# The opening of a transformer stack: where the first weights land, which vectors load first, and how the first row tiles are normalised

## What was changed

The scale and shift of the first norm and the q, k, v bias come first among the vectors, load from ScalarE's queue, and have a transpose and a copy of their own; the other vectors are turned after the first k. The eight pieces of the q and k weights land in the eight buffers of `probs`, which nothing uses yet, and the four of v in the four of `w_raw`; all twelve are issued at once. Statistics, inverse deviation, normalisation and weight subtraction go tile by tile. On ScalarE the v splits stand ahead of the evictions of q and k.

```diff
@@ -272,12 +272,14 @@
     added_phase = [None, 0, 1, 2, 3, 4, 5]
 
     vec_at, vec_cols, vec_names = {}, 0, []
-    for name in ([n for pair in norms for n in pair] + [n for three in biases.values() for n, _ in three]
+    for name in (list(norms[0]) + [biases[0][0][0]] + [n for pair in norms for n in pair] + [n for three in biases.values() for n, _ in three]
                  + [n for n, _ in hidden_bias.values()]):
         if name not in vec_at:
             vec_at[name] = vec_cols
             vec_names.append(name)
             vec_cols += ins[name].shape[0] // P
+    first_vecs = vec_names[0:3]
+    first_cols = vec_at[vec_names[3]]
 
     ctx = ExitStack()
     with ctx:
@@ -317,7 +319,7 @@
         stats = sb("stats", [P, XIN, 6])
         moments = sb("moments", [P, XIN, 2])
         rstd = sb("rstd", [P, XIN, 2])
-        minus_half = sb("minus_half", [P, TT])
+        minus_half = sb("minus_half", [P, 1])
         rowmin = sb("rowmin", [P, ITEMS])
         rowsum = sb("rowsum", [P, ITEMS])
         rinv = sb("rinv", [P, TT * G])
@@ -326,10 +328,12 @@
         SCORE, TRANS, AV = 0, 4, 6
 
         const_done = sem("const_done")
+        first_loaded = sem("first_loaded")
         vec_loaded = sem("vec_loaded")
         vec_turned = sem("vec_turned")
         vec_done = sem("vec_done")
         w_loaded = [sem(f"w_loaded{i}") for i in range(RAW)]
+        qk_loaded = [sem(f"qk_loaded{i}") for i in range(2 * KT)]
         w_hi_done = sem("w_hi_done")
         w_lo_done = {"pool": sem("w_lo_pool"), "dve": sem("w_lo_dve")}
         bias_loaded = sem("bias_loaded")
@@ -422,12 +426,25 @@
             where, n = low_no[piece]
             engine.wait_ge(w_lo_done[where], n + 1)
 
+        def raw_of(piece):
+
+            n = piece_no[piece]
+            return probs[:, n, :] if n < 2 * KT else w_raw[:, n % RAW, :]
+
+        def raw_loaded(engine, piece):
+            n = piece_no[piece]
+            if n < 2 * KT:
+                engine.wait_ge(qk_loaded[n], 16)
+            else:
+                engine.wait_ge(w_loaded[n % RAW], 16 * (n // RAW - 2 * KT // RAW + 1))
+
         def fetch(engine, piece):
             phase, slot, kt = piece
             n = piece_no[piece]
-            if n >= RAW:
+            if n >= 2 * KT + RAW:
                 wait_low(engine, pieces[n - RAW])
-            engine.dma_start(w_raw[:, n % RAW, :], weights[phase][slot](kt)).then_inc(w_loaded[n % RAW], 16)
+            landed = qk_loaded[n] if n < 2 * KT else w_loaded[n % RAW]
+            engine.dma_start(raw_of(piece), weights[phase][slot](kt)).then_inc(landed, 16)
 
         def slot_pieces(phase, slot):
             return [(phase, slot, kt) for kt in range(KT)]
@@ -557,7 +574,7 @@
 
             for t in range(TT):
                 load_tile(("l", 0, t))
-            for name in vec_names:
+            for name in vec_names[3:]:
                 n = ins[name].shape[0] // P
                 sp.dma_start(vec_rows[vec_at[name]:vec_at[name] + n, :], ins[name].rearrange("(t p) -> t p", p=P))\
                     .then_inc(vec_loaded, 16)
@@ -586,16 +603,20 @@
                 phase, slot, kt = piece
                 n = piece_no[piece]
                 pool.wait_ge(w_hi_done, n + 1)
-                nc.gpsimd.tensor_tensor(w_lo[:, slot, kt, :], w_raw[:, n % RAW, :], w_hi[:, slot, kt, :].bitcast(f32),
+                nc.gpsimd.tensor_tensor(w_lo[:, slot, kt, :], raw_of(piece), w_hi[:, slot, kt, :].bitcast(f32),
                                         ALU.subtract).then_inc(w_lo_done["pool"], 1)
 
-            def normalise_tile(key):
+            def inverse_deviation(key):
                 n, i = ln_no[key] + 1, x_slot(key)
                 pool.wait_ge(ln_mom, n)
                 nc.gpsimd.tensor_scalar(rstd[:, i, 0:1], moments[:, i, 1:2], EPS, None, ALU.add).then_inc(ln_eps, 1)
-                pool.wait_ge(ln_eps, n - TT + 1)
+                pool.wait_ge(ln_eps, n)
                 nc.gpsimd.tensor_tensor(rstd[:, i, 1:2], rstd[:, i, 0:1], minus_half[:, 0:1], ALU.pow).then_inc(ln_rstd, 1)
-                pool.wait_ge(ln_rstd, n - TT + 1)
+
+            def normalise_tile(key):
+                n, i = ln_no[key] + 1, x_slot(key)
+                inverse_deviation(key)
+                pool.wait_ge(ln_rstd, n)
                 nc.gpsimd.tensor_scalar(xin[:, i, :], xin[:, i, :], moments[:, i, 0:1], rstd[:, i, 1:2],
                                         ALU.subtract, ALU.mult).then_inc(ln_norm, 1)
 
@@ -704,11 +725,8 @@
                     for piece in late:
                         weight_low(piece)
 
-            pool.wait_ge(ln_mom, TT)
-            nc.gpsimd.tensor_scalar(rstd[:, 0:TT, 0:1], moments[:, 0:TT, 1:2], EPS, None, ALU.add).then_inc(ln_eps, 1)
-            pool.wait_ge(ln_eps, 1)
-            nc.gpsimd.tensor_tensor(rstd[:, 0:TT, 1:2], rstd[:, 0:TT, 0:1], minus_half[:, :].unsqueeze(2), ALU.pow)\
-                .then_inc(ln_rstd, 1)
+            for t in range(TT):
+                inverse_deviation(("l", 0, t))
             for t in range(TT):
                 tile_high(("l", 0, t))
             mask_part(0, 0)
@@ -892,6 +910,8 @@
                 opening = u in OPENS and s == 0
                 amid, ends = tiles_in(u, s)
                 scores(u, s)
+                if u == 0 and s == 0:
+                    pe.wait_ge(vec_done, 2)
                 if not (u in OPENS and s < 2):
                     values(quad - 2)
                 for g in range(G):
@@ -942,8 +962,9 @@
                         tile_turn(("e", u + 1, 2 * t + 1))
 
             pe.wait_ge(const_done, 3)
-            pe.wait_ge(vec_loaded, 16 * len(vec_names))
-            nc.tensor.transpose(psum[:, AV, 0:vec_cols], vec_rows, ident[0:vec_cols, 0:vec_cols]).then_inc(vec_turned, 1)
+            pe.wait_ge(first_loaded, 16 * len(first_vecs))
+            nc.tensor.transpose(psum[:, AV, 0:first_cols], vec_rows[0:first_cols, :], ident[0:first_cols, 0:first_cols])\
+                .then_inc(vec_turned, 1)
             for t in range(TT):
                 tile_turn(("l", 0, t))
             for chain in CHAINS:
@@ -951,6 +972,11 @@
                     qk_part(("q", chain[0], 0), kt)
                 for kt in range(KT):
                     qk_part(("k", chain[0], 0), kt)
+                if chain[0] == 0:
+                    pe.wait_ge(vec_loaded, 16 * (len(vec_names) - len(first_vecs)))
+                    pe.wait_ge(vec_done, 1)
+                    nc.tensor.transpose(psum[:, AV, 0:vec_cols], vec_rows, ident[0:vec_cols, 0:vec_cols])\
+                        .then_inc(vec_turned, 1)
                 for u in chain:
                     for s in range(QUADS):
                         attention_slot(u, s)
@@ -976,7 +1002,7 @@
                 phase, slot, kt = piece
                 n = piece_no[piece]
                 dve.wait_ge(w_hi_done, n + 1)
-                nc.vector.tensor_tensor(w_lo[:, slot, kt, :], w_raw[:, n % RAW, :], w_hi[:, slot, kt, :].bitcast(f32),
+                nc.vector.tensor_tensor(w_lo[:, slot, kt, :], raw_of(piece), w_hi[:, slot, kt, :].bitcast(f32),
                                         ALU.subtract).then_inc(w_lo_done["dve"], 1)
 
             def add_residual(key):
@@ -1124,25 +1150,30 @@
                     for piece in slot_pieces(4, 2):
                         weight_low(piece)
 
-            for t in range(TT):
-                tile_stats(("l", 0, t))
-            for t in range(TT):
-                if t == 0:
-                    dve.wait_ge(ln_rstd, 1)
+            def normalise_first(t):
+                dve.wait_ge(ln_rstd, t + 1)
                 nc.vector.tensor_scalar(xin[:, t, :], xin[:, t, :], moments[:, t, 0:1], rstd[:, t, 1:2],
                                         ALU.subtract, ALU.mult).then_inc(ln_norm, 1)
-            for piece in slot_pieces(0, 0):
-                weight_low(piece)
+
+            tile_stats(("l", 0, 0))
             dve.wait_ge(vec_turned, 1)
-            nc.vector.tensor_copy(vecs[:, :], psum[:, AV, 0:vec_cols]).then_inc(vec_done, 1)
+            nc.vector.tensor_copy(vecs[:, 0:first_cols], psum[:, AV, 0:first_cols]).then_inc(vec_done, 1)
+            for t in range(1, TT):
+                tile_stats(("l", 0, t))
+                normalise_first(t - 1)
+                weight_low((0, 0, t - 1))
+            normalise_first(TT - 1)
+            weight_low((0, 0, TT - 1))
             tile_low(("l", 0, 0))
             tile_low(("l", 0, 1))
             weight_low((0, 1, 0))
+            tile_low(("l", 0, 2))
             weight_low((0, 1, 1))
-            tile_low(("l", 0, 2))
             tile_low(("l", 0, 3))
             weight_low((0, 1, 2))
             weight_low((0, 1, 3))
+            dve.wait_ge(vec_turned, 2)
+            nc.vector.tensor_copy(vecs[:, first_cols:], psum[:, AV, first_cols:vec_cols]).then_inc(vec_done, 1)
             for chain in CHAINS:
                 for u in chain:
                     for s in range(QUADS):
@@ -1201,7 +1232,7 @@
```

(41 more changed lines are left out.)

## What the kernel has to compute

```
def layernorm(x, scale, bias):
    m = jnp.mean(x, axis=-1, keepdims=True)
    v = jnp.mean(jnp.square(x - m), axis=-1, keepdims=True)
    return (x - m) * jax.lax.rsqrt(v + EPS) * scale + bias
...
ln_out = layernorm(hidden_states, ln1_s, ln1_b)
qkv = ln_out @ w_qkv + b_qkv
q, k, v = jnp.split(qkv, 3, axis=-1)
ctx = merge_heads(attention(split_heads(q), split_heads(k), split_heads(v), ltor_mask))
x = hidden_states + ctx @ w_ao + b_ao
...
```

## Baseline

| what | value |
|---|---|
| time, median of 3 | 2243.06 us (2242.87 to 2246.73) |
| the profiled execution: its time, its span | 2244.65 us, 2242.9 us |
| busy share of the span: PE, ACT, DVE, POOL | 95%, 66%, 58%, 34% |
| PE busy from 0 to 38 us, from 38 to 60 us | 12.49 us, 19.95 us |
| first activation table load on ACT | 2.62 us, for 1.28 us |
| one weight split on ACT (high), on DVE (low) | 0.63 us, 0.69 us |
| statistics of one row tile on DVE | 0.69 us and 0.18 us |
| issue of one vector load | 0.29 us |

### Its profile

How to read it: one execution, slowest core, us unless ns; L and a number is a source line. 1 busy time by engine, 2 the same in 40 slices (tenths; PEclk the granted TensorE clock), 3 DMA queues, 4 the chain that set the end, 5 groups by cost and what they waited for, 6 DMA issues and landing times.

```text
span 2242.9 us, 44136 instructions
## 1 busy us (share of the span) xinstructions
PE 2124.6 (95%) x16897; PEld 1606.8 (72%) x16897; DVE 1308.6 (58%) x2449; ACT 1489.4 (66%) x3396; POOL 765.0 (34%) x713
## 2 busy tenths in 40 slices
PE   5999999989999999889999999999999979999999
PEld 3677777757677776667887877677777758877787
DVE  4888888887888888863343234454545453333331
ACT  4888888888888888872333235888888883235321
POOL 3412122171433224354554234140404154347320
PEclk9999999999999999999999999999999999999999
DMA  5001010021111111303123223010101122223111
GB/s 165 11 1 58 1 61 27 30 75 49 53 58 45 47 48 44 100 29 103 57 92 120 77 94 113 7 53 26 54 20 59 44 86 66 78 92 110 60 52 52
DMA packets 73719, 135.55 MB, mean 60 GB/s; under 512 B 8252, under 2 KB 8872, under 8 KB 73512
## 3 DMA queue, kind: packets, MB, share of 16 engines
q1 hardware_dynamic: 71784, 129.59, 17.5%
q10 hardware_dynamic: 1728, 3.15, 0.4%
HBM read 103.34 MB, written 29.36 MB: 59 GB/s over the span
## 4 chain that ended last, share of the span: by engine, by line
PE 74%; POOL 8%; DVE 8%; ACT 5%; issue 4%; DMA 0%; SPq 0%; ACTq 0%; POOLq 0%; DVEq 0%
PE psum L732 15%; PE psum L733 15%; PE psum L734 15%; PE psum L835 12%; PE psum L858 8%; PE psum L873 6%; POOL xin L599 5%; DVE probs L999 3%; PE psum L827 2%; DVE probs L1021 2%; ACT xin L1164 2%; POOL rstd L597 2%; ACT pT L1189 1%; ACT probs L1195 1%; DVE encT_lo L973 1%
## 5 line engine op out<-in xcount | busy, mean ns | idle before, releaser
L1195 ACT ACTIVATE probs<-probs,rowmin 128x512 f32<-128x512 f32 x768 | 550.9, 722 | 36.5 <-DVE rowmin L1021 33.7
L1189 ACT ACTIVATE pT<-psum 128x512 f32<-128x512 f32 x768 | 449.8, 594 | 133.1 <-PE psum L835 130.0
L835 PE MATMUL psum<-ident,probs 128*128 128x128 f32 x3072 | 471.0, 278 | 20.3 <-ACT pT L1189 16.4
L835 PEld LDWEIGHTS psum<-ident,probs 128*128 128x128 f32 x3072 | 364.4, 142 | 140.5 <-issue 62.4
L1021 DVE CUSTOM_DVE_ANT_0 probs<-probs,maskadd 128x512 f32<-128x512 f32 x512 | 382.4, 789 | 3.3
L999 DVE SCALAR_TENSOR_TENSOR probs<-psum,mask 128x2048 f32<-128x2048 f32 x128 | 293.1, 2290 | 135.1 <-PE psum L858 134.7
L1230 ACT ACTIVATE probs<-psum,vecs 128x512 f32<-128x512 f32 x128 | 88.1, 689 | 422.7 <-PE psum L734 422.7
L873 PEld LDWEIGHTS psum<-pT,v_sb 128*32 128x32 f32 x6144 | 159.8, 111 | 154.9 <-issue 84.9
L1048 DVE TENSOR_TENSOR hT_lo<-probs,hT_hi 128x512 fp32r<-128x512 f32 x128 | 99.4, 785 | 283.7 <-ACT hT_hi L1237 283.7
L599 POOL TENSOR_SCALAR xin<-xin,moments,rstd 128x512 f32<-128x512 f32 x108 | 245.1, 2270 | 11.8
L613 POOL COPY rspread<-rinv 128x512 f32<-128x512 f32 x48 | 40.4, 842 | 607.0 <-DVE rinv L1030 607.0
(11 more groups left out here) (78 smaller groups left out, 3715.3 us busy)
## 6 DMA issues: line engine op xcount, KB each, us to landing
resid<-res SPq DMA_DIRECT2D x96, 256.0 KB, 2.0
xin<-resid SPq DMA_DIRECT2D x96, 256.0 KB, 3.4
res<-resid SPq DMA_DIRECT2D x96, 256.0 KB, 3.8
xin<-in_ctx SPq DMA_DIRECT2D x32, 256.0 KB, 4.5
w_raw<-in_L_xattn_w SPq DMA_DIRECT2D x32, 256.0 KB, 3.7
xin<-in_x SPq DMA_DIRECT2D x16, 256.0 KB, 4.8
res<-in_x SPq DMA_DIRECT2D x16, 256.0 KB, 4.3
mask<-in_mask_Bx1xSxS_ff SPq DMA_DIRECT2D x16, 256.0 KB, 2.6
```

What stands on the lines that cost most here:

```text
L835: end = nc.tensor.transpose(dst[:, kt * P:(kt + 1) * P], probs[:, n % PROBS, kt * P:(kt + 1) * P], ident[:, :])
L1189: nc.scalar.activation(pT[:, n % G, :, :].rearrange("p k q -> p (k q)"), psum[:, TRANS + e % 2, :], ACT.Copy)\
L1195: nc.scalar.activation(probs[:, n % PROBS, :], probs[:, n % PROBS, :], ACT.Exp, bias=rowmin[:, c:c + 1], scale=-1.0, accum_out=rowsum[:, c ...
```

## Timing with the edit

About level: a run takes 0.47% less time than it did.

The changed kernel takes 2233.22 us (median of 5; 2231.94 to 2241.16), the kernel before 2246.69 us (median of 5; 2242.87 to 2246.83). The ratio is 0.9953, with a 95% interval of 0.9935 to 0.9971: of 2243 us that is 10.5 us less, between 6.5 and 14.6 us. The two medians lie 13.5 us apart, inside that interval, since executions of one kernel spread over 4 and 9 us.

A forecast was written before the change was run, and what follows sets the result against it. The opening waits for TensorE's first q matmul, held by ScalarE's chain; TensorE, busy 95% of the span, carries the start to the end. q 9.1 us earlier plus v's 2 to 3.5: about 11.5 us, 2231.5 us, range 2228.5 to 2236.0.

The forecast's parts named there:

- The direction, the path and the sum: Whole kernel: q starts 9.1 us earlier, v saves 2 to 3.5 us; about 11.5 us in all; faster by over 0.2% 0.93.
- the 2.4 us that the sum has for them: Behind the scores: low parts of v ready by about 26.5, before scores at 29; forecast as 2 to 3.5 us saved.
- The main cause: Opening, ScalarE's weight splits: fifth fetch waits 8.31 us for a ring buffer, free only after all four tiles are normalised.
- q 9.1 us earlier: Opening, TensorE's first q matmul: starts near 20.0 us instead of 29.13, 9.1 us earlier.
- ScalarE's issue: Opening, ScalarE: three vector loads and twelve weight pieces, 0.47 us a piece, issued until about 7.3 us.
- VectorE "just ahead": Opening, VectorE: interleaved statistics, normalisations and subtractions, about 2 us a tile from 9.3, stay just ahead of ScalarE's staging.
- The step that was rightly sized: v: First v matmuls: 1.95 us wait and 0.63 us matmuls instead of 0.39 go; 2 to 3.5 us more saved.
- The second vector transpose: After the first k: the added transpose, about 0.4 us, hides beside the eviction of k.
- The way to slower: ScalarE's queue can't hold twelve pieces, issue held beyond 20 us: q later than before, 2248 us; slower 0.02.

## Looking back

### Why the prediction was right in its path and wrong in two of its steps

**The direction, the path and the sum.** Forecast were an earlier start that reaches the end because TensorE is busy 95% of the span, 11.5 us in all, 2231.5 us. Measured were 10.74 us at the second masking of scores on VectorE, where the opening is over (the mark in what follows), and a time of 2233.22 us, a ratio of 0.9953 (0.9935 to 0.9971). The opening is the cause: behind it the two kernels keep the same distance over long stretches, 10.2 us from the 16th masking to the 58th (but for one of them, at 10.0) and 8.1 us from the 65th to the 125th. The 12.3 us between the two profiled spans aren't a finer measure. A second run of the same changed kernel stood 5.1 us ahead at its end, with the same opening (38.77 us against 38.98 at the mark); the distance moves by up to two microseconds at a few places, in one of them with the granted clock of TensorE (down by 2.1 us at 0.94 and by 0.5 us at 0.98), and over whole spans the mean clock was 0.992 and 0.990. That the sum came so near the 10.74 us was in part luck: q fell 2.46 us short, the steps behind the scores gave 1.1 us more than the 2.4 us that the sum has for them, and 0.53 us came unforeseen.

**The main cause.** Before the change, ScalarE stood 8.31 us before its second weight split. Its fetch needed a buffer of the ring of four; the buffer came free with VectorE's first q subtraction; and that stood behind the normalisation of all four row tiles, which ran from 10.82 to 12.74 us (the prediction takes 10.82 for its end). The subtraction in the kernel before:

```profile
12.65 0.69 DVE L979 TENSOR_TENSOR w_lo<-w_raw,w_hi 128x512 fp32r<-128x512 f32 x1
```

The change cuts this knot twice, with buffers that need no wait and with subtractions put between the tiles. One cut was enough: with the ring put back alone q came 0.64 us and the second masking 0.17 us later, with the normalisation in one go put back alone 0.91 and 0.62 us earlier, with both put back 4.99 and 5.32 us later, the masking at 44.30 us. And in the kernel before, three subtractions moved ahead of the normalisations, with nothing else changed, brought the wait to 2.16 us and q from 29.13 to 24.55. The prediction named the chain rightly (the buffer comes free only after all four tiles are normalised), but counted the ring as the thing to be removed; the runs show that the order on VectorE was as good a place.

The other half of the 10.74 us, 49.72 - 44.30 = 5.42, is there with ring and order both put back. Left in were the early vectors and the early v splits. Of the 5.42 us, 3.55 lie between the scores and the mark, where the wait of v and its slow stretch are gone, 1.68 are an earlier q (27.45 instead of 29.13 us), and 0.19 lie between. Put back alone, the vectors cost 1.09 us at q, and the v splits 1.97 us between the scores and the mark.

**The step that failed: q 9.1 us earlier.** It was 6.67 (22.46 instead of 20.0 us). Two terms of it were wrong: the issue ended 1.52 us later than forecast, and from the fourth tile's staging to q it took 3.20 us instead of 1.6; ScalarE's splits and staging between them took 0.66 us less than forecast.

- *ScalarE's issue*, taken as 0.47 us for each piece, from four pieces issued before the change, and ending at 7.3 us. Twelve pieces took 4.42 + 2.37 = 6.79 us, 0.57 each, and the issue ended at 8.8. This passes on to q: with the four v pieces issued by SyncE instead, the issue ended 2.01 us earlier and q came 1.98 us earlier, and in two more runs in which the issue ended 0.15 and 0.35 us later q came 0.15 and 0.35 us later. Why an issue took longer is not shown; with eight pieces in a row it was 0.60 us each. The Trainium skill, "DMA: Bandwidth & Descriptors", section "Issuing engines are not separate DMA queues", says that all transfers share 16 DMA engines whoever starts them, and that spreading the issue saves only the time to initiate them, "which is usually small relative to the DMA itself". The sharing agrees with these runs: with the k and v pieces issued early from SyncE's queue, the fourth q piece landed in turn with them, at 11.80 us, and at 10.31 us with those issued later. One issue was small beside its transfer here too (0.57 us, against 5.3 us or more to the landing); it counted because twelve of them held the engine that had the next work of the chain to do.
- *VectorE "just ahead"*. It was behind. When the fourth tile had been staged, at 19.26 us, VectorE was in one k subtraction and had the third tile and another k subtraction to do first, at 1.09 us each instead of 0.68, while GpSimd rounded a tile and made the mask. So the fourth tile's low part was done 3.05 us after its staging; the forecast had 1.3. With VectorE put in another order (all normalisations, then the q subtractions, then the four tiles, then k) q started at 20.22 us, 2.24 us earlier, of which 0.25 us came from an issue that happened to end earlier. The Trainium skill, "GPSIMD Engine Reference", section "1. Specifications", says that GpSimd's SBUF interfaces are shared with VectorE, with contention for VectorE instructions that have two SBUF inputs. The subtractions have two, and the trace agrees for these two; the next one took 0.68 us beside the same mask, so the rule alone doesn't tell which ones are slowed.

**The step that was rightly sized: v.** Forecast were 2 to 3.5 us from the wait of v and its slow matmuls. From the scores to the second masking the change saved 3.54 us, the upper end. The wait belongs to the place of the v splits: put back between and behind the evictions of q and k, they made v wait 1.99 us again. The other 1.6 us are the stretch at a granted clock of 0.51 behind that wait, and they are partly luck: in the kernel before with three subtractions moved, the same wait was followed by a longer stretch at 0.50, while in the changed kernel with the wait put back the clock stayed at 1.00.

**Small terms.** The second vector transpose hid as forecast: the scores came 0.74 us after k's eviction began, as before. The q and k matmuls took 0.53 us less up to the scores, which was not forecast. That is no gain of the change: a second run of the changed kernel took 0.34 us less again, and other versions of it up to 9.07 us, more than the 8.97 of the kernel before.

**The way to slower** that was named, a queue that holds ScalarE until nearly all pieces had landed, didn't occur: ScalarE's issue ended at 8.8 us, when two of the twelve pieces had landed. Whether the 0.57 instead of 0.47 us for a piece is a weak form of it isn't shown.

### What to carry to other kernels

When a wait for a buffer is long, look at what the engine that frees it does first: with the early vectors and v splits in place, subtractions put between the normalisations gave 5.15 us at the second masking, new buffers 5.94, and the two cures together, 5.32, no more than one. Issue time counts as work of the engine that issues, and what a second queue starts early takes transfer time from what is needed first (the fourth q piece landed 1.5 us later), so order the issues by when the data are needed. And for a change in one stage, compare marks inside the profile: the second masking of scores repeated to 0.2 us, while executions of one kernel spread over 9 us.

### What the runs showed of the hardware

- While SyncE was issuing too, the issue of a 256 KB load on ScalarE's queue took 0.47 us each for four in a row (the kernel before), 0.60 for eight (the v pieces issued by SyncE) and 0.57 for twelve (the change); single issues later in the program took 0.33 us. What makes them longer wasn't tried.
- With the q pieces on ScalarE's queue and the k and v pieces on SyncE's, the loads of the two queues landed in turn: ScalarE's at 7.34, 8.74, 10.42 and 11.80 us, SyncE's at 8.45, 9.70, 11.08 and 11.96.
- A wait of TensorE of nearly 2 us was followed by a granted clock of 0.51 for 3.5 us before the change, of 0.50 for at least 5 us in the kernel before with three subtractions moved, and of 1.00 in the changed kernel with the v splits put back. A wait of a length doesn't settle the clock that follows it.
- In the first q matmuls the starts are 0.43 us apart and then 0.23, before and after the change, though the granted clock is recorded as 1.00 over both stretches; in the recorded stretch at 0.51 they are 0.43 apart as well. The change of spacing came after thirteen matmuls before the change, after ten in the changed kernel and after eight in a second run of it; what sets it wasn't tried.
